# Transformer-like layer on one core: batch 5's second norm is turned by TensorE instead of by DMA, and the drain's orders are rewritten by hand

## The chip, the cores and the metric

One core of a Trainium2 chip runs the whole kernel. The metric is the device time of one execution in microseconds, the median of several runs. In the profile the engines are PE (TensorE: matmuls and transposes), DVE (VectorE), ACT (ScalarE), POOL (GpSimd) and SP (SyncE, which here only orders DMAs). PEld is the loading of PE's stationary operand.

## What is computed

The input x has 8 batches of 512 rows of 256 numbers. The reference, shortened:

```python
def _L0_attn_ref(x, Wq, Wk, Wv, Wo, gn_weight, gn_bias):
    ...
    def step(S, qkv_t):
        S = g * S + k_t[..., :, None] * v_t[..., None, :]
        y_t = jnp.einsum('bhde,bhd->bhe', S, q_t)
    ...
    out = (out - mean) * jax.lax.rsqrt(var + EPS)      # per batch and head
    out = out.reshape(B, L, D) * gn_weight + gn_bias
    return out @ Wo.T
def _L0_ffn_ref(x, weights, scale, bias):
    w = (weights >= 0.0) * 2.0 - 1.0
    y = jnp.einsum('bsi,oi->bso', x, w) * scale + bias
    return jnp.clip(y, -100, 100)
x = x + _L0_attn_ref(_layernorm(x), ...)
x = x + _L0_ffn_ref(_layernorm(x), ...)
```

Per batch: a layer norm, a decayed linear attention over 8 heads, a group norm of its output (the "affine" step below applies it), an output projection, a residual; then a second layer norm, a product with signs, scale, bias, clip, and a second residual.

## The kernel before

The work is cut by batch (0 to 7); a batch is four tiles of 128 rows (numbered 0 to 3, or two "halves" of two tiles). Every engine has its own order of steps, written out by hand as a list of calls at the end of each engine's block; semaphores join the engines. The batches overlap: while batch b is projected, batch b-2 is in its second half. Batches 6 (`LAST - 1`) and 7 (`LAST`) end in a drain, in which no projections of later batches are left to cover waits.

**The group norm.** DVE takes statistics (for batch 7 `last_stats`, L842), joins them (`gn_rows`, L739), PE averages over a head's rows (`head_averages(b, 0)`, L487), DVE forms the deviation (`gn_deviation`, L751 to L755), PE averages again (`head_averages(b, 1)`, L489), DVE adds epsilon (`gn_variance`, tile gve, L760), POOL raises to -1/2. For batch 7 this is `last_deviation_y` (grs_last, L1351), then `last_affine_steps` on DVE (L849 to L855), then `last_norm_y(t)` applies the affine step to tile t out of PSUM into yn_last (DVE L863, ACT L1184), and `last_out(t)` (PE, L552) projects it.

**The second norm.** `residual` (DVE, L775) adds the projection to x and sums rows into sum2; `mean2` (nm, L784); ACT squares (`squares_x1`, L1162); `variance2` (DVE ve, L789); `deviation2` (POOL rs, L1316, nb, L1318); `norm2` (ACT xn2, L1169). The normed rows then have to be turned for PE, in two half-precision parts, high and low. For batches 0 to 5 ACT writes the high part (`copy_hi`, L1176), DVE the low part (`x2_low`, L794), and SP orders two DMA transposes (`transpose_x2`, L292) into x2T; `ffn` (PE, L515) waits for both. For batch 6 PE turns xn2 itself (`late_transposes`, L563, PSUM banks 2 and 3), ACT copies the high part out (`late_hi`, L1205), DVE the low part (`late_low`, L832), and `late_ffn` (L529) follows. `scale_ffn` (L799), `add_bias` (POOL, L1322), `clip` (DVE, L804) and `add_x1` (POOL res, L1327) end a batch.

**Batch 7** has steps of its own by tile: `last_residual` (L871), `last_mean` (L876), `last_square` (ACT, L1192), `last_variance` (L880), `last_deviation` (POOL, L1355), `last_norm` (DVE L890 for tile 0, ACT L1198 for the others), `last_transposes` (PE, L576), `last_turned` (ACT, L1209), `last_ffn` (PE, L589), `last_clip`, `last_sum`, and a store for each tile. Its rows of x are loaded by `load_x1(7)` (SP, L278), which waits until batch 4's second residual is done, since it reuses that buffer.

`spin(n)` (L598) issues n matmuls whose results nobody reads. The orders of the drain, on PE and on DVE:

```python
last_outputs(3); out_projection(6, 0); out_projection(6, 1); spin(4); head_averages(7, 0); spin(3)
head_averages(7, 1); spin(7); ffn(5, 0); ffn(5, 1); spin(2); late_transposes(0); last_out(0)
last_out(1); late_transposes(1); last_out(2); late_ffn(0); last_out(3); late_ffn(1); last_bias(0)
```

## Time and profile before

| | |
|---|---|
| median of 3 runs | 193.53 us (193.42 to 194.6) |
| the profiled execution | 194.89 us |
| its span, first to last instruction | 192.7 us |
| outside the span | 2.19 us |
| PE busy | 180.1 us (93%) |
| DVE busy | 163.2 us (85%) |
| ACT busy | 135.4 us (70%) |
| POOL busy | 91.7 us (48%) |

The span is cut into 40 slices on the profile's page; PE is at 90% or more in nearly all of them and falls to 60 to 80% in the last five. All start times below are microseconds from the span's start. A row's own length includes the tail of an instruction in which the next one already runs.

### The profile page before, as it was taken

How to read it: one execution, taken by the hardware profiler on the slowest of the kernel's cores; microseconds unless marked ns; L12 is line 12 of the kernel's file. 1: busy time of each engine (PE TensorE's matmuls, PEld its weight loads, DVE VectorE, ACT ScalarE, POOL GpSimd, SP SyncE). 2: the span in 40 equal slices, each digit the busy share in tenths (PEclk: the TensorE clock that was granted, in tenths of full speed). 3: DMA queues.
4: the chain of work that ended last, by engine and by line, in shares of the span. 5: the costliest groups of instructions: out<-in, count | busy, mean ns of one | idle time of the engine just before them, and what ended most of it. 6: DMA issues, size and time to landing. Idle time of an engine off the chain costs nothing.

```text
span 192.7 us, 6871 instructions
## 1 busy us (share of the span) xinstructions
PE 180.1 (93%) x2680; PEld 131.2 (68%) x2680; DVE 163.2 (85%) x430; ACT 135.4 (70%) x338; POOL 91.7 (48%) x145
## 2 busy tenths in 40 slices
PE   7779999999999999999999999999999999968883
PEld 2435766857866876794887877678658887637662
DVE  1989997678899969796999876997998999878994
ACT  2367879779698797988377746982979439646460
POOL 3433315525806674220069639333746267646823
PEclk9999999999999999999999999999999999999999
DMA  6986091964119306024003690359744373098026
GB/s 184 360 276 216 3 319 42 170 167 76 46 68 112 112 2 109 9 57 56 3 0 58 55 224 2 60 121 237 166 82 111 111 112 112 0 130 309 11 101 219
DMA packets 40870, 22.20 MB, mean 115 GB/s; under 512 B 26115, under 2 KB 40198, under 8 KB 40838
## 3 DMA queue, kind: packets, MB, share of 16 engines
q1 hardware_dynamic: 40566, 21.51, 47.9%
q8 instruction: 21, 0.34, 0.8%
q10 hardware_dynamic: 272, 0.26, 0.4%
q14 instruction: 11, 0.09, 0.2%
HBM read 11.28 MB, written 4.19 MB: 80 GB/s over the span
## 4 chain that ended last, share of the span: by engine, by line
PE 64%; DVE 15%; DMA 9%; ACT 4%; issue 3%; POOL 1%; SPq 1%; DVEq 0%; ACTq 0%; POOLq 0%
PE ps L370 17%; PE ps L501 8%; PE ps L411 8%; PE ps L387 8%; PE ps L444 5%; DMA x2T<-x2t 5%; PE ps L515 4%; PE ps L452 3%; PE ps L398 3%; DMA xT<-xt 2%; PE ps L425 2%; PE ps L589 2%; DMA xs<-x 2%; PE ps L487 2%; DVE st L992 1%
## 5 line engine op out<-in xcount | busy, mean ns | idle before, releaser
L370 PE MATMUL ps<-xT,w16T 128*128 128x512 f16 x192 | 45.4, 379 | 1.4 <-ACT w16T L1224 0.8
L716 DVE TENSOR_TENSOR probs<-ps,sq 128x1024 f32<-128x1024 f32 x32 | 38.6, 1215 | 3.1 <-PE ps L411 2.9
L370 PEld LDWEIGHTS ps<-xT,w16T 128*128 128x128 f16 x192 | 17.5, 98 | 20.7 <-ACT w16T L1224 2.1
L387 PE MATMUL ps<-w16T,xT 128*128 128x256 f16 x192 | 23.3, 273 | 0.0
L1327 POOL TENSOR_TENSOR res<-f,x 128x512 f32<-128x512 f32 x12 | 16.6, 1389 | 12.2 <-DVE f L804 12.2
L1316 POOL TENSOR_TENSOR rs<-ve,neg_half 128x4 f32<-128x4 f32 x7 | 7.7, 1107 | 28.6 <-DVE ve L789 28.6
L387 PEld LDWEIGHTS ps<-w16T,xT 128*128 128x128 f16 x192 | 18.5, 98 | 3.2 <-issue 0.4
L1169 ACT ACTIVATE xn<-x,nb,rs 128x256 f32<-128x256 f32 x28 | 14.5, 590 | 7.3 <-POOL nb L1318 7.3
L411 PE MATMUL ps<-qT,kT 32*128 32x128 f32 x512 | 18.8, 283 | 0.7 <-DVE kT L705 0.7
L411 PEld LDWEIGHTS ps<-qT,kT 32*128 32x128 f32 x512 | 15.8, 186 | 4.3 <-issue 4.3
L1322 POOL TENSOR_TENSOR f<-f,rows_f 128x512 f32<-128x512 f32 x12 | 15.8, 1321 | 5.1 <-DVE f L799 5.1
L1162 ACT ACTIVATE unread<-x,nm 128x256 f32<-128x256 f32 x28 | 14.0, 500 | 4.7 <-DVE nm L784 4.7
L1296 POOL TENSOR_SCALAR xn<-xs,nm,rs 128x256 f32<-128x256 f32 x28 | 15.6, 568 | 2.8 <-DVE xt L683 2.2
L501 PE MATMUL ps<-wo,yh 128*128 128x256 f16 x112 | 16.8, 272 | 0.0
L444 PE MATMUL ps<-probs,v 128*32 128x128 f32 x480 | 16.2, 275 | 0.0
L1120 ACT COPY v<-ps 128x512 f32<-128x512 f32 x16 | 9.4, 585 | 8.6 <-PE ps L387 8.6
L444 PEld LDWEIGHTS ps<-probs,v 128*32 128x32 f32 x480 | 12.3, 109 | 3.2 <-issue 2.8
L1137 ACT COPY wide_state<-state 32x192 f32<-32x192 f32 x32 | 11.1, 347 | 4.7 <-DVE state L727 4.4
L515 PE MATMUL ps<-wsign,x2T 128*128 128x256 f16 x96 | 12.1, 273 | 1.4 <-DMA x2T<-x2t 1.4
L775 DVE SCALAR_TENSOR_TENSOR x<-ps,out_scale,x 128x256 f32<-128x256 f32 x28 | 12.4, 479 | 0.9 <-PE ps L501 0.7
L733 DVE BATCH_NORM_STATS2 gst<-y 128x6 f32<-128x256 f32 x28 | 10.5, 416 | 2.9 <-ACT y L1143 2.8
L1103 ACT ACTIVATE unread<-xs,nm 128x256 f32<-128x256 f32 x24 | 11.9, 499 | 0.8 <-POOL nm L1278 0.8
(168 smaller groups left out, 399.0 us busy)
## 6 DMA issues: line engine op xcount, KB each, us to landing
x<-x SPq DMA_DIRECT2D x8, 512.0 KB, 4.3
xs<-x SPq DMA_DIRECT2D x7, 512.0 KB, 3.7
res_out<-res SPq DMA_DIRECT2D x6, 512.0 KB, 4.9
dq<-decay_q SPq DMA_DIRECT2D x1, 512.0 KB, 5.6
dk<-decay_k SPq DMA_DIRECT2D x1, 512.0 KB, 7.5
res_out<-res SPq DMA_DIRECT2D x2, 256.0 KB, 2.4
res_out<-fl SPq DMA_DIRECT2D x4, 128.0 KB, 2.0
xs<-x ACTq DMA_DIRECT2D x1, 256.0 KB, 3.7
```

The source lines that it names most:

```text
L370: mm = pe.matmul(ps[:, n, :], w16T[m][:, pw, k, chunk(g)], xT[b % 2][:, px, :, k, :], start=(k == 0 and i == 0), stop=(k == KC - 1 and i = ...
L387: mm = pe.matmul(ps[:, n, j * D:(j + 1) * D], xT[b % 2][:, px, t, k, :], w16T[2][:, pw, k, :], start=(i == 0), stop=(i == 3 * KC - 1))
L411: mm = pe.matmul(ps[:, h, c % 2 * D + g * P:c % 2 * D + (g + 1) * P], kT[b % 2][rows, g, chunk(c)], qT[b % 2][rows, g, chunk(c)], start=Tr ...
L444: mm = pe.matmul(ps[h * DH:(h + 1) * DH, Y + pair, at:at + P], v[b % 2][:, c, g * P + h * DH:g * P + (h + 1) * DH], probs[c][:, h, g, :], ...
L501: mm = pe.matmul(ps[:, n, j * D:(j + 1) * D], (yh, yl)[py][:, k, chunk(t)], wo16[:, pw, k, :], start=(i == 0), stop=(i == 3 * KC - 1))
L515: mm = pe.matmul(ps[:, n, j * D:(j + 1) * D], x2T[:, part, t, k, :], wsign[:, k, :], start=(i == 0), stop=(i == 2 * KC - 1))
L716: dve.tensor_tensor(probs[c][:, :, :, :], ps[:, 0:HG, at:at + D].rearrange("p h (g t) -> p h g t", g=KC), causal.rearrange("p (a e t) -> p ...
L1162: act.activation(unread2[:, j, :], x1[b % 3][:, j, :], ACT.Square, bias=nm2[:, j:j + 1], accum_out=sqr2[:, j:j + 1]).then_inc(sqr2_ok, 1)
L1169: ins = act.activation(xn2[:, j, :], x1[b % 3][:, j, :], ACT.Identity, bias=nb2[:, j:j + 1], scale=rs2[:, j:j + 1])
L1296: ins = pool.tensor_scalar(xn[:, j, :], xs[b % 2][:, j, :], nm1[b % 2][:, j:j + 1], rs1[:, j:j + 1], ALU.add, ALU.mult)
L1322: pool.tensor_tensor(f[:, two(half), :], f[:, two(half), :], by_tile(1), ALU.add).then_inc(bias_ok, 1)
L1327: pool.tensor_tensor(res[b % 2][:, two(half), :], f[:, two(half), :], x1[b % 3][:, two(half), :], ALU.add).then_inc(res_ok, 1)
```

## The change

Batch 5 (`LATE = LAST - 2`) now takes the way of batch 6: PE turns xn2 (bank 2 for both halves, `LATE_T`), ACT and DVE copy the parts out, `ffn(5, half)` waits for them half by half, and the two DMA transposes, `copy_hi(5)` and `x2_low(5)` are gone. Tile 3 of batch 7's affine step goes from DVE to ACT (`LAST_YN`). The drain's orders on PE, DVE, ACT and POOL are rewritten; some spins move, two are added, and some write bank 5 instead of bank 1. On SP `load_x1(7)` follows `load_x1(6)` directly. On ACT, at the start of the kernel, `weight_high(2)` goes ahead of `copy_wT(1, 0)`.

```diff
+        LATE, LATE_T = LAST - 2, [2, 2, 2, 3]
-        LAST_YN = [(yn_dve, 1), (yn_dve, 2), (yn_sb, 15), (yn_dve, 3)]
+        LAST_YN = [(yn_dve, 1), (yn_dve, 2), (yn_sb, 15), (yn_sb, 16)]
...
-            transpose_x2(4); load_x1(6); transpose_x2(5); load_x1(7); store(3); ...
+            transpose_x2(4); load_x1(6); load_x1(7); store(3); ...
...
             def ffn(b, half):
-                pe.wait_ge(x2T_in, 32 * (b + 1))
+                if b < LATE:
+                    pe.wait_ge(x2T_in, 32 * (b + 1))
+                else:
+                    pe.wait_ge(hi_sb, LATE + half + 1)
+                    pe.wait_ge(lo_sb, LATE + half + 1)
...
             def last_out(t):
                 if t > 1:
-                    pe.wait_ge(lo_sb, LAST + t - 2)
+                    pe.wait_ge(lo_sb, LATE + 2 + t - 1)
...
-            def late_transposes(half):
+            def late_transposes(b, half):
+                first = 2 * (b - LATE)
                 pe.wait_ge(masked, NT * B)
-                pe.wait_ge(xn2_ok, 2 * (LAST - 1) + half + 1)
-                if half == 1:
+                if b > LATE or half:
+                    pe.wait_ge(lo_sb, LATE + (2 if b > LATE else 1))
+                if b > LATE and half:
                     pe.wait_ge(*LAST_YN[3])
+                pe.wait_ge(xn2_ok, 2 * b + half + 1)
...
-            last_outputs(3); out_projection(6, 0); out_projection(6, 1); spin(4); head_averages(7, 0); spin(3)
-            head_averages(7, 1); spin(7); ffn(5, 0); ffn(5, 1); spin(2); late_transposes(0); last_out(0)
-            last_out(1); late_transposes(1); last_out(2); late_ffn(0); last_out(3); late_ffn(1); last_bias(0)
-            last_bias(1); last_bias(2); last_bias(3); last_transposes(0); last_transposes(1); last_ffn(0)
+            last_outputs(3); spin(2); out_projection(6, 0); out_projection(6, 1); head_averages(7, 0)
+            late_transposes(5, 0); spin(4); head_averages(7, 1); spin(4); late_transposes(5, 1); ffn(5, 0)
+            last_out(0); last_out(1); ffn(5, 1); spin(2, Y + 1); late_transposes(6, 0); late_transposes(6, 1)
+            spin(3, Y + 1); last_out(2); last_out(3); late_ffn(0); late_ffn(1); last_bias(0); last_bias(1)
+            last_bias(2); last_bias(3); spin(3, Y + 1); last_transposes(0); last_transposes(1); last_ffn(0)
...
-            copy_wT(1, 0)
             weight_high(2)
+            copy_wT(1, 0)
...
-            norm_y(6, 1); norm2(5, 0); norm2(5, 1); copy_hi(5); squares_x1(6, 0); squares_x1(6, 1); last_norm_y(2)
-            norm2(6, 0); norm2(6, 1); late_hi(0); late_hi(1); last_square(0); last_square(1); last_square(2)
+            norm_y(6, 1); norm2(5, 0); norm2(5, 1); late_hi(5, 0); squares_x1(6, 0); late_hi(5, 1); squares_x1(6, 1)
+            last_norm_y(2); last_norm_y(3); norm2(6, 0); norm2(6, 1); late_hi(6, 0); last_square(0); late_hi(6, 1)
...
-            add_x1(4, 0); add_bias(4, 1); add_x1(4, 1); last_deviation_y(); deviation2(6); add_bias(5, 0)
-            add_bias(5, 1); add_x1(5, 0); add_x1(5, 1); last_deviation(0); last_deviation(1); last_sum(0)
+            add_x1(4, 0); add_bias(4, 1); last_deviation_y(); add_x1(4, 1); deviation2(6); add_bias(5, 0)
+            add_bias(5, 1); add_x1(5, 0); last_deviation(0); add_x1(5, 1); last_deviation(1); last_sum(0)
```

The diff leaves out DVE's order and the steps' other waits. DVE, from batch 7's statistics on, in the kernel before (gst_last is their tile, x2t the low part for the DMA, gve the variance, yn_last the affine step's result):

```order
254 L842 BN_STATS gst_last<-ps 128x6 x8
255 L775 SCALAR_TENSOR_TENSOR x_0,sum<-ps,out_scale,x_0 128x256 x2
256 L794 TENSOR_TENSOR x2t<-xn,x2t 128x1024
257 L739 BN_AGGR gmv<-gst_last 128x2 x2
258 L784 TENSOR_SCALAR nm<-sum 128x2
259 L804 TENSOR_SCALAR f<-f 128x512
260 L743 TENSOR_TENSOR gm<-gmv,unscale_v 128x2
261 L744 TENSOR_TENSOR gv<-gmv,unscale_v 128x2
262 L751 TENSOR_TENSOR gdev<-ps,gm 128x2
```

And in the changed kernel, DVE from the same place (L845 is `late_low`, L787 `residual`, L796 `mean2`):

```order
254 L855 BN_STATS gst_last<-ps 128x6 x8
255 L751 BN_AGGR gmv<-gst_last 128x2 x2
256 L755 TENSOR_TENSOR gm<-gmv,unscale_v 128x2
257 L756 TENSOR_TENSOR gv<-gmv,unscale_v 128x2
258 L787 SCALAR_TENSOR_TENSOR x_0,sum<-ps,out_scale,x_0 128x256 x2
259 L763 TENSOR_TENSOR gdev<-ps,gm 128x2
260 L764 COPY gmean<-ps 128x2
261 L767 SCALAR_TENSOR_TENSOR gz<-gdev,gv 128x1 x2
262 L816 TENSOR_SCALAR f<-f 128x512
263 L772 TENSOR_SCALAR gve<-ps 128x2
264 L845 TENSOR_TENSOR x2T<-ps,x2T 128x512
265 L787 SCALAR_TENSOR_TENSOR x_0,sum<-ps,out_scale,x_0 128x256 x2
```

The joining of batch 7's statistics moved ahead of the residuals of batch 6, and the low part of batch 5 behind gve.

PE, from the second head average to the projections of batch 7's tiles, in the kernel before (L598 spins, L515 and L529 the sign products of batches 5 and 6, L563 transposes, L552 `last_out`):

```order
202 L489 MATMUL ps<-gz,sq 128x2
203 L598 MATMUL ps<-w16T 128x512 x7
204 L515 MATMUL ps<-wsign,x2T 128x256 x16
205 L598 MATMUL ps<-w16T 128x512 x2
206 L563 MATMUL ps<-sq,xn 128x128 x4
207 L552 MATMUL ps<-wo,yn_last 128x256 x4
208 L563 MATMUL ps<-sq,xn 128x128 x4
209 L552 MATMUL ps<-wo,yn_last 128x256 x2
210 L529 MATMUL ps<-wsign,x2T 128x256 x8
211 L552 MATMUL ps<-wo,yn_last 128x256 x2
212 L529 MATMUL ps<-wsign,x2T 128x256 x8
```

And in the changed kernel, where the same steps are L492, L609, L522, L536, L573 and L559:

```order
203 L492 MATMUL ps<-gz,sq 128x2
204 L609 MATMUL ps<-w16T 128x512 x4
205 L573 MATMUL ps<-sq,xn 128x128 x4
206 L522 MATMUL ps<-wsign,x2T 128x256 x8
207 L559 MATMUL ps<-wo,yn_last 128x256 x4
208 L522 MATMUL ps<-wsign,x2T 128x256 x8
209 L609 MATMUL ps<-w16T 128x512 x2
210 L573 MATMUL ps<-sq,xn 128x128 x8
211 L609 MATMUL ps<-w16T 128x512 x3
212 L559 MATMUL ps<-wo,yn_last 128x256 x4
213 L536 MATMUL ps<-wsign,x2T 128x256 x16
```

`last_out(2)` and `last_out(3)` now stand together ahead of both halves of batch 6's sign product, where one half stood between them.

## Rows read from the trace of the kernel before

**Rows 1.** Chain of waits, the drain: start us, us, what

```profile
169.02 4.83 DMA x2T<-x2t
173.99 1.05 PE ps L515 x8
```

**Rows 2.** PE in order of time: start us, us, what [idle before <-releaser]

```profile
164.57 0.60 PE L501 MATMUL ps<-wo,yh 128*128 128x256 f16 x4
...
167.18 1.03 PE L598 MATMUL ps<-w16T 128*128 128x512 f16 x4
169.37 0.58 PE L487 MATMUL ps<-gmv,avg_v 128*128 128x1 f32 x4 [1.16 <-DVE gmv L739]
...
171.21 0.35 PE L489 MATMUL ps<-gz,sq 128*128 128x2 f32 x2 [0.59 <-DVE gz L755]
...
176.16 0.60 PE L563 MATMUL ps<-sq,xn 128*128 128x128 f32 x4
...
180.00 1.04 PE L529 MATMUL ps<-wsign,x2T 128*128 128x256 f16 x8
181.41 1.10 PE L552 MATMUL ps<-wo,yn_last 128*128 128x256 f32 x4 [0.37 <-issue]
...
184.30 0.63 PE L576 MATMUL ps<-sq,xn 128*128 128x128 f32 x4 [0.38 <-DVE xn L890]
```

**Rows 3.** DVE in order of time

```profile
164.34 1.67 DVE L842 BATCH_NORM_STATS2 gst_last<-ps 128x6 f32<-128x128 f32 x8
...
168.85 0.38 DVE L739 BATCH_NORM_AGGREGATE gmv<-gst_last 128x2 f32<-128x24 f32 x2
...
170.18 0.88 DVE L755 SCALAR_TENSOR_TENSOR gz<-gdev,gv 128x1 f32<-128x1 f32 x2
...
171.98 0.15 DVE L760 TENSOR_SCALAR gve<-ps 128x2 f32<-128x2 f32 x1
...
173.31 0.17 DVE L789 TENSOR_SCALAR ve<-sqr 128x4 f32<-128x4 f32 x1
173.42 0.73 DVE L863 TENSOR_SCALAR yn_last<-ps,gscale_last,gbias_last 128x128 f32<-128x128 f32 x2
...
180.63 0.68 DVE L832 TENSOR_TENSOR x2T<-ps,x2T 128x512 f16<-128x512 f32 x1
...
183.75 0.41 DVE L890 TENSOR_SCALAR xn<-x,nm,rs 128x256 f32<-128x256 f32 x1
```

**Rows 4.** DVE's clip, all twelve: ns min/median/max, first and last start

```profile
L804 DVE TENSOR_SCALAR f<-f x12: 408/418/1309, 102.7 to 179.3; 128x512 f32<-128x512 f32 x12
```

**Rows 5.** ACT in order of time

```profile
172.11 0.51 ACT L1162 ACTIVATE unread<-x,nm 128x256 f32<-128x256 f32 x1 [1.74 <-DVE nm L784]
...
174.88 2.08 ACT L1169 ACTIVATE xn<-x,nb,rs 128x256 f32<-128x256 f32 x4 [0.65 <-POOL nb L1318]
176.87 0.56 ACT L1205 CAST x2T<-ps 128x512 f16<-128x512 f32 x1
```

**Rows 6.** POOL in order of time

```profile
169.65 1.27 POOL L1327 TENSOR_TENSOR res<-f,x 128x512 f32<-128x512 f32 x1 [2.72 <-DVE f L804]
172.22 0.71 POOL L1351 TENSOR_TENSOR grs_last<-gve,neg_half 128x2 f32<-128x2 f32 x1 [1.30 <-DVE gve L760]
...
179.04 1.27 POOL L1327 TENSOR_TENSOR res<-f,x 128x512 f32<-128x512 f32 x1
```

**Rows 7.** SP's order of `load_x1(7)`, and the landing of the five loads from 80 us on

```profile
170.94 0.37 SPq L278 DMA_DIRECT2D x<-x  x1
...
DMA to landing us min/median/max: 3.5/3.8/5.8
```

**Rows 8.** The start of the kernel, DVE and POOL

```profile
14.47 0.88 DVE L980 SCALAR_TENSOR_TENSOR w<-wn,rowinv,w 128x256 f16<-128x256 f32 x2 [0.47 <-ACT w L1219]
...
21.78 0.23 POOL L1278 TENSOR_SCALAR nm<-sum 128x4 f32<-128x4 f32 x1 [2.09 <-ACT unread L1084]
```

**Rows 9.** The drain, in one stretch: us, busy (x instructions) by engine, PEclk, DMA share, GB/s

```profile
164.60:184.30 19.70, 16.17 (x110) 11.37 (x107) 16.87 (x65) 11.89 (x30) 11.38 (x11) 1.00 0.56 133
```

More of the change, by code:

```diff
@@ L306, in store_late @@
                 sp.wait_ge(*LATE_RES[half])
-                sp.dma_start(out_v[LAST - 1][:, two(half), :], res[0][:, two(half), :]).then_inc(stored[0], 16)
+                sp.dma_start(out_v[LAST - 1][:, two(half), :],
+                             res[0][:, two(half), :]).then_inc(stored[0], 16)
             def store_last(t):
@@ L522, in late_ffn @@
                 n = bank(f"F{half}", LAST - 1, ffn_sb, 2 * (LAST - 1) + half + 1)
-                pe.wait_ge(hi_sb, LAST + half)
-                pe.wait_ge(lo_sb, LAST + half)
+                pe.wait_ge(hi_sb, LATE + 2 + half + 1)
+                pe.wait_ge(lo_sb, LATE + 2 + half + 1)
                 for j in range(2):
@@ L826, in late_norm_y, with late_low @@
                                   ALU.add).then_inc(yn_dve, 1)
-            def late_low(half):
-                dve.wait_ge(hi_sb, LAST + half)
+            def late_low(b, half):
+                first = 2 * (b - LATE)
+                dve.wait_ge(hi_sb, LATE + first + half + 1)
                 if half == 0:
-                    dve.wait_ge(ffn_ps, 2 * (LAST - 1))
-                dve.tensor_tensor(x2T[:, 1, two(half), :, :].rearrange("p j k t -> p (j k t)"), ps[:, 2 + half, :],
+                    dve.wait_ge(ffn_ps, 2 * b)
+                dve.tensor_tensor(x2T[:, 1, two(half), :, :].rearrange("p j k t -> p (j k t)"), ps[:, LATE_T[first + half], :],
                                   x2T[:, 0, two(half), :, :].rearrange("p j k t -> p (j k t)"),
@@ L1166, in norm2 @@
                 act.wait_ge(nb2_ok, b + 1)
-                need(act, lo_sb, b)
+                if b <= LATE:
+                    need(act, lo_sb, b)
+                else:
+                    act.wait_ge(x2T_ps, 2)
                 for j in range(2 * half, 2 * half + 2):
@@ L1196, in last_norm, with late_hi @@
                 act.wait_ge(nb3_ok, t // 2 + 1)
-                act.wait_ge(x2T_ps, 2)
+                act.wait_ge(x2T_ps, 4)
                 act.activation(xn2[:, t, :], x1[LAST % 3][:, t, :], ACT.Identity, bias=nb3[:, t:t + 1],
                                scale=rs3[:, t:t + 1]).then_inc(x2_act, 1)
-            def late_hi(half):
-                act.wait_ge(x2T_ps, half + 1)
+            def late_hi(b, half):
+                first = 2 * (b - LATE)
+                act.wait_ge(x2T_ps, first + half + 1)
                 if half == 0:
-                    act.wait_ge(ffn_ps, 2 * (LAST - 1))
-                act.copy(x2T[:, 0, two(half), :, :].rearrange("p j k t -> p (j k t)"), ps[:, 2 + half, :]).then_inc(hi_sb, 1)
+                    act.wait_ge(ffn_ps, 2 * b)
+                act.copy(x2T[:, 0, two(half), :, :].rearrange("p j k t -> p (j k t)"),
+                         ps[:, LATE_T[first + half], :]).then_inc(hi_sb, 1)
             def last_turned(t):
-                act.wait_ge(x2T_ps, 2 + t + 1)
+                act.wait_ge(x2T_ps, 4 + t + 1)
                 act.copy(turned[:, t, :, :], ps[:, Y + t % 2, 0:D].rearrange("p (k t) -> p k t", k=KC)).then_inc(turned_act, 1)
@@ L1241, in _ @@
             copy_wT(0, 1)
+            weight_high(2)
             copy_wT(1, 0)
-            weight_high(2)
             copy_wT(1, 1)
```

29 lines of the change are left out of this document (15 added, 14 removed).

## The prediction

> **What bounds the kernel now.** I read the 40 slices first: PE is full from slice 4 to slice 35, so until about 168 us PE's queue sets the time. Then I read the chain of waits backwards from its end, and last the four engines' rows of the drain side by side. The chain goes through the DMA transpose of batch 5: 4.83 us of transfer [rows 1], behind which PE's sign product starts at 173.99. That looks like the price to be won. But PE shows what the transfer really costs there: the product stands behind seven spins and waited 0.89 us, and PE also waited 1.16 and 0.59 us for DVE's group norm of batch 7 [rows 2]. The end is set by batch 7's chain: its last norm on DVE at 183.75 [rows 3], its transposes at 184.30 [rows 2], and behind these a queue of PE work that is the same in both kernels. So the question is one number: when can PE start batch 7's first transposes, before 184.30 or after?
>
> **The common starting point.** Up to 164.57, where batch 6's projection starts [rows 2], no engine's order is changed but for the swap at the start. From there I lay the new orders out by hand with the durations of the rows.
>
> **Group norm of batch 7, earlier.** Its statistics end at 166.01 (164.34 and 1.67) and were joined only at 168.85, behind residuals and the low part for the DMA [rows 3]. Now they are joined at once, by 166.4. PE gets two spins first: four take 1.03, two about 0.43 without the tail, so the projections, 2.61 long (164.57 to 167.18), end at 167.6 [rows 2]. The first head average starts there, not at 169.37: 1.75 earlier. gz started 0.81 behind it (169.37 to 170.18) and lasts 0.88 [rows 3]: 168.43 to 169.31. The second average follows 0.15 later, as before (171.06 to 171.21), takes 0.35, and gve comes at 169.85, against 171.98: **2.1 us earlier**. The four spins and the first transposes lie beside gz and cost nothing: 167.62 + 0.44 + 0.44 + 0.86 is 169.4.
>
> **Affine step.** POOL raises gve from 170.1 to 170.8 (0.24 behind, 0.71 long, [rows 6]). DVE however has batch 5's low part (0.61 without tail, [rows 3]), two residuals and two means in front, 1.6 us, and reaches the affine steps at 171.5. From POOL's result to the first tile took 0.49 (172.93 to 173.42), so tile 0 starts at 172.05, against 173.42, and ends at 172.8. Of the 2.1 us 1.4 are left. Tile 1 follows at once, where it stood behind the scaling of batch 5 and so behind the DMA. `last_out(0)` starts at 172.9.
>
> **Batch 5 by PE.** Its norm is ready at 166.6, the first half is turned at 168.1, the second at 170.75 (it waits for the low part of the first), the first sign product runs at 171.2, the second at 174.65. No DMA, no wait of 0.89 us. What it adds, 8 transposes (four take 0.60 with the tail, [rows 2]; 0.44 without), stands where PE spun. ACT's copy and DVE's low part cost what they did (two of 0.56 and of 0.69, for one each over the double width).
>
> **Batch 6's norm, later.** Its squares on ACT need the means, which DVE now forms at 171.4, behind batch 5's low part; before, the first half's squares were done by then. ACT then does four squares of 0.51 [rows 5] with a copy of 0.5 between, until 174.1, so DVE's ve comes at 174.15, against 173.31: **0.84 later**. ve to norm is 1.57 (173.31 to 174.88), the norm 2.08 [rows 3, 5]: 175.7 to 177.8. Tile 3's affine step on ACT (0.7) fits into ACT's gap from 174.8 to 175.7, so moving it costs nothing; were that gap gone it would cost those 0.7 us in this chain. The high part of the first half runs at 177.7 to 178.3, the low part to 179.0, `last_out(2)` at 179.15. A square of batch 7 stands before the second high part: 179.3; low part to 180.0; `last_out(3)` at 180.15. It was at 181.41 [rows 2], since DVE sat in a clip of 1.31 us [rows 4] and PE had a sign product in between. That is **1.26 earlier**.
>
> **The last join.** Both halves of batch 6's sign product now come behind `last_out(3)`, so the first ends at 182.03 (181.0 and 1.04), against 181.04 (180.00 and 1.04) [rows 2]: 1.0 later. DVE's queue has its scaling (0.61), its bias (0.7 with the wait for the scaling) and the shift ahead of batch 7's first norm: 182.06 + 0.61 + 0.11 + 0.6 + 0.07 is 183.45, against 183.75 [rows 3]. PE follows 0.55 behind DVE's start, as before: 184.0, against 184.30. The three new spins end at 183.9 and fit just ahead. **The drain gives 0.3 us.** Everything else that was won ends up as waiting for batch 6.
>
> **The start.** DVE waited 0.47 us for ACT's weight, which now comes first [rows 8], and PE's first scores can start up to 0.5 earlier. But POOL's second half of the next norm waits for ACT's row sums until 21.78 [rows 8], and these do not move; PE's transposes need it at 23.1, where they started at 23.2. So 0.1 us, between 0 and 0.5.
>
> **Sum.** 0.3 and 0.1 are 0.4 us. The profiled execution took 194.89 us, 192.7 of it span; it would take 194.5, with a span of 192.3. It lies 1.36 above the median of the runs, which I put down to no place in the program, so the median would be 193.53 - 0.4, or 193.1. One per cent, 1.9 us, is about what a measurement of this kernel can tell from no change. The sum of some thirty small steps may be off by 0.8 each way: its own range is 192.3 to 193.9.
>
> **Load and port.** A wait is put under new load. `load_x1(7)` waits for POOL's last residual of batch 4, which moved behind grs_last: it ran at 169.65 [rows 6] and now runs 170.8 to 172.05, so SP orders the load at 172.05, against 170.94 [rows 7]. The landing is not shown for this order; loads took 3.5 to 5.8, median 3.8 [rows 7], and with nothing ahead in the queue I take the median: 175.85. Batch 7's first residual, which could start at 174.95, waits for it, and with it what stands behind it on DVE (0.4, the second scaling 0.6, a residual and two means, 0.7) until 177.6. That still lies ahead of 178.3, where batch 6's high part is ready. The slack is 0.7.
>
> The second thing is a clip. Eleven of the twelve took about 0.42, one 1.31 [rows 4]: it started at 179.28 while POOL's residual ran from 179.04 to 180.31 [rows 6], and ended 0.28 behind it. In the new order the clip of batch 5's first half stands at 178.9, between the two low parts of batch 6, and POOL's bias for the second half ends at 178.35 in my layout, 0.6 ahead. The Trainium skill, SBUF — State Buffer, section Who interferes with whom, says that such a VectorE instruction in a two-port mode and a GpSimd instruction share a pair of ports, and that the one which issues second is blocked until the first is done. The trace's 1.31 us agrees. By the rows without that rule a late bias costs nothing and the sum stays 193.1; with it, a bias that is still running holds the second low part by up to 0.9, and the sum is 194.0.
>
> **Rivals.**
>
> *A, the load and the clip together: slower.* If the load takes 5.8 us it lands at 177.85. The low part of the first half moves from 178.3 to 179.5; POOL's bias comes at 179.0 to 180.3; the clip starts at 180.1 and is held until 180.55; the second low part ends at 181.2, against 180.0, and `last_out(3)` and all behind it are 1.2 later. That is 0.8 slower than before, 194.3. It decides from a landing more than 4.5 us behind the order. For it: one load of five took 5.8, and the order is late now. Against it: nothing stands ahead in the queue. Chance 0.15.
>
> *B, the early group norm carries through: faster.* If batch 6's norm is not last (means or squares run before I think, so that ve is at 173.3 or sooner), the 2.1 us of gve stay: PE would start the last transposes near 182.2 and the median be 191.4. For it: PE waits less at every stage. Against it: ACT's squares cannot start before DVE's means, and DVE's list puts these behind a step that waits for ACT. Chance 0.12.
>
> *C, the new spins and the late sign product bind: no gain.* Two spins at 165 push every step of the group norm, three stand directly ahead of batch 7's transposes, and the first sign product of batch 6 is 1.0 late. If DVE reaches batch 7's first norm 0.4 later than in my layout, for instance through a second held clip (the one of the second half, which starts at 180.8 just as POOL's residual ends), the drain gives nothing: 193.6 to 194.0. Chance 0.18.
>
> **How the numbers follow.** The forecast, 193.1, gets 0.55. C adds 0.18, A 0.15, B 0.12. The range takes in A's 194.3 with some room and stops short of B's 191.4: 191.8 to 194.6. Faster by over 1% (below 191.6) is most of B: 0.12. Slower by over 1% (above 195.5) needs A with a longer landing or a step that I missed: 0.05. Within 1%: 0.83.
>
> **What the profile of the changed kernel would show.** gve near 169.85 and the first affine tile near 172.05; batch 6's ve at 174.15, later than 173.31; a wait of PE for ACT's norm of about 1 us ahead of the transposes of batch 6, and one of 0.9 us ahead of `last_out(0)`; DVE waiting for the load until 175.9 and then for batch 6's high part; no clip of 1.3 us; PE's last transposes at 184.0; DVE's wait of 0.47 us at the start gone. The granted clock should stay at its upper level, since it was 1.00 over the whole drain [rows 9], through a wait of 1.16 us [rows 2]. The prediction is wrong if batch 6's ve comes before 173.3, if the load lands after 176.6, or if the start of the kernel moves PE by more than 0.1 us.

## The result, and what the profile after shows

The changed kernel takes 195.39 us (median of 14, 194.87 to 196.82), the kernel before 194.12 in the same session (median of 14, 193.25 to 195.34): a ratio of 1.0063, interval 1.0038 to 1.0088. It is slower, by less than one per cent. The forecast was 193.1, with a range of 191.8 to 194.6; the time measured lies 0.8 above the range. Below, the upper clock of PE is 2.4 GHz and the lower 1.2; a run's mean granted clock is given as a share of the upper.

The whole drain of the changed kernel, as one stretch (the columns are those of [rows 9]):

```profile
164.60:184.40 19.80, 17.40 (x117) 12.30 (x115) 16.14 (x62) 11.85 (x33) 11.05 (x12) 1.00 0.26 83
```

PE is busier than before (17.40 us against 16.17), the DMA share is halved, and the last transposes come no sooner. PE in order of time, to be laid beside [rows 2]:

```profile
164.45 0.61 PE L609 MATMUL ps<-w16T 128*128 128x512 f16 x2
164.89 0.60 PE L504 MATMUL ps<-wo,yh 128*128 128x256 f16 x4
...
167.51 0.50 PE L490 MATMUL ps<-gmv,avg_v 128*128 128x1 f32 x4
167.88 0.63 PE L573 MATMUL ps<-sq,xn 128*128 128x128 f32 x4
...
170.40 0.63 PE L573 MATMUL ps<-sq,xn 128*128 128x128 f32 x4
170.87 1.04 PE L522 MATMUL ps<-wsign,x2T 128*128 128x256 f16 x8
173.18 1.96 PE L559 MATMUL ps<-wo,yn_last 128*128 128x256 f32 x8 [1.28 <-DVE yn_last L876]
...
177.19 0.63 PE L573 MATMUL ps<-sq,xn 128*128 128x128 f32 x4 [0.74 <-ACT xn L1185]
178.18 0.63 PE L573 MATMUL ps<-sq,xn 128*128 128x128 f32 x4 [0.35 <-ACT xn L1185]
...
184.38 0.72 PE L587 MATMUL ps<-sq,xn 128*128 128x128 f32 x4
```

The first average stands at 167.51 (forecast 167.6), batch 5's two halves are turned at 168.5 and 171.0 (168.1 and 170.75), its first sign product starts at 170.87 (171.2). `last_out(0)` waits 1.28 us for the affine tile, batch 6's transposes 0.74 for ACT's norm. The last transposes are at 184.38; 184.0 was forecast. DVE in order of time, for [rows 3]:

```profile
169.53 0.16 DVE L772 TENSOR_SCALAR gve<-ps 128x2 f32<-128x2 f32 x1 [0.59 <-PE ps L492]
...
171.02 0.79 DVE L796 TENSOR_SCALAR nm<-sum 128x2 f32<-128x2 f32 x2
...
172.30 1.57 DVE L876 TENSOR_SCALAR yn_last<-ps,gscale_last,gbias_last 128x128 f32<-128x128 f32 x4
173.79 0.68 DVE L845 TENSOR_TENSOR x2T<-ps,x2T 128x512 f16<-128x512 f32 x1
174.38 0.16 DVE L801 TENSOR_SCALAR ve<-sqr 128x4 f32<-128x4 f32 x1
...
175.66 0.48 DVE L884 SCALAR_TENSOR_TENSOR x<-ps,out_scale_raw,x 128x256 f32<-128x256 f32 x1 [0.53 <-DMA x<-x]
```

gve comes at 169.53 (forecast 169.85), the affine tile at 172.30 (172.05), ve of batch 6 at 174.38 (174.15), the residual behind the load at 175.66 (175.9). One row is out of line: the two means took 0.79 us. Beside them POOL ran this:

```profile
170.45 1.27 POOL L1345 TENSOR_TENSOR res<-f,x 128x512 f32<-128x512 f32 x1
```

It ends at 171.72, the means at 171.81. The other thing is behind the drain: what SP waited for there, in us in total, times, longest.

```profile
SPq L342 <- DMA res_out<-fl: 2.0, 1, 2.0
...
SPq L314 <- DVE fl L917: 0.4, 1, 0.4
SPq L40 <- PEq L40: 0.2, 1, 0.2
```

The last of the four stores is ordered 0.4 us after its data is there; in the kernel before it follows at once. The wait for the last landing (L342) is 2.0 us; in the kernel before it is 1.4:

```profile
SPq L339 <- DMA res_out<-fl: 1.4, 1, 1.4
```

So against the profiled execution of before, the layout was met within 0.4 us at the last transposes. That explains little of the 2.3 us between 193.1 and 195.39. The cause had to be sought in the kernel before as well.

### The profile page after: what moved, and what is told of

It reads as the page before. It is cut to its first block, busy times and chain, and to the rows that moved or that the text cites. A ratio compares the mean times of both kernels' runs of the same rounds, so it can differ in the third digit from the quotient of the medians.

```text
span 193.6 us, 6897 instructions
## 1 busy us (share of the span) xinstructions
PE 181.1 (94%) x2690; PEld 131.8 (68%) x2690; DVE 162.7 (84%) x429; ACT 135.8 (70%) x341; POOL 92.3 (48%) x145
## 4 chain that ended last, share of the span: by engine, by line
PE 78%; DVE 7%; DMA 6%; ACT 4%; issue 2%; POOL 1%; SPq 1%; ACTq 0%; DVEq 0%; POOLq 0%
PE ps L373 21%; PE ps L504 8%; PE ps L390 8%; PE ps L414 7%; PE ps L447 7%; PE ps L522 5%; DMA x2T<-x2t 5%; PE ps L455 4%; PE ps L401 3%; PE ps L559 2%; PE ps L428 2%; PE ps L600 2%; DMA xs<-x 2%; PE ps L490 2%; PE ps L609 1%
## 5 line engine op out<-in xcount | busy, mean ns | idle before, releaser
L414 PE MATMUL ps<-qT,kT 32*128 32x128 f32 x512 | 18.8, 283 | 0.1
L787 DVE SCALAR_TENSOR_TENSOR x<-ps,out_scale,x 128x256 f32<-128x256 f32 x28 | 12.4, 479 | 0.8 <-PE ps L504 0.7
L522 PE MATMUL ps<-wsign,x2T 128*128 128x256 f16 x96 | 12.3, 273 | 0.7 <-DMA x2T<-x2t 0.5
```

Of the source, the lines that this page charges most:

```text
L414: mm = pe.matmul(ps[:, h, c % 2 * D + g * P:c % 2 * D + (g + 1) * P], kT[b % 2][rows, g, chunk(c)], qT[b % 2][rows, g, chunk(c)], start=Tr ...
L522: mm = pe.matmul(ps[:, n, j * D:(j + 1) * D], x2T[:, part, t, k, :], wsign[:, k, :], start=(i == 0), stop=(i == 2 * KC - 1))
```

## The experiments

There are eighteen of them, in five sessions; each ratio is to the kernel before on the same chip in its own session. The kernel before has 123 runs beside them. Its own runs at the upper clock have medians of 193.5 to 193.8 from session to session.

**The kernel before, again** (no edit).

> The kernel before once more, unchanged, for a second trace and for what the measurement calls no change. Theory T (transfer): the profiled execution of before, 1.36 us above its median, was one in which the DMA transposes of batch 5 landed late (4.83 us behind their order); usual executions have them about 1.3 us sooner, so that the kernel before is really 1.3 us shorter than the trace from which I worked. Then a second trace shows a span near 191.3 with a landing of 3.5 us, or again 192.7 with 4.8. Theory S (start): the spread comes from the loads at the start or the steady part; then the drain, from 164.57 to the end, is 28.1 us long in this trace too and the start of the drain lies elsewhere. Theory E (end): it comes from the last stores. Ratio to before 1.000 within 0.004.

194.43 us, ratio 1.0026 [0.9998, 1.0055], profiled at 193.38. Its twelve runs fall apart: seven at 194.38 and above, three at 193.24 to 193.38. In its trace the pair of DMA transposes lands in 3.3 us, where the profiled execution of before had 4.8 to 5.2, and the span is 191.2 us against 192.7: what theory T forecast. So a kernel can stand at 1.003 of itself, and the profiled execution on which the prediction was built (194.89) is one kind out of several.

**The swap at the start, undone and alone.** In the changed kernel without it, and in the kernel before with it:

```diff
-            weight_high(2)
             copy_wT(1, 0)
+            weight_high(2)
             copy_wT(1, 1)
```

> The changed kernel with ACT's two steps at the start back in the old order. My prediction's term for the swap was a gain of 0.1 us (0 to 0.5), so this would be 0.1 to 0.4 us slower than the changed kernel, ratio to before 1.007 to 1.009. Rival: the swap shifts the steady part against the loads and costs what was lost; then this comes back to 1.000 to 1.002 and the drain is no slower than before.

> The kernel before with only ACT's swap at the start. If the swap is worth what the trace says (the drain's first projection started at 164.45 behind two spins, so 0.3 to 0.5 us earlier), ratio 0.998 to 0.999. Rival: it moves a transfer against another and costs up to 1 us, ratio 1.005.

Without it 194.98, ratio 1.0052 [1.0023, 1.0081]; alone 194.20, 1.0007 [0.9978, 1.0036]. In the traces of the kernel before and its variants batch 6's projection starts anywhere from 164.0 to 164.7 us (164.10 with the swap), in those of the changed kernel and its variants with two spins ahead at 164.8 to 165.0 (164.84 without the swap). The swap is worth nothing that can be measured, near the 0.1 us of the forecast. In the kernel before with the swap the pair landed late, as in [rows 1].

**Batch 6's means and variance earlier**, in the changed kernel, on DVE:

```diff
-            ... residual(6, 1); gn_deviation(7); ... residual(6, 3); mean2(6, 0); mean2(6, 1)
-            last_affine_steps(); last_norm_y(0); last_norm_y(1); late_low(5, 1); variance2(6); ...
+            ... residual(6, 1); mean2(6, 0); gn_deviation(7); ... residual(6, 3); mean2(6, 1)
+            last_affine_steps(); last_norm_y(0); variance2(6); last_norm_y(1); late_low(5, 1); ...
```

> The changed kernel with the first mean of batch 6 formed right after its two residuals on DVE, ahead of the deviation, and its variance between the first two affine tiles. My theory is that batch 6's norm is what took the early group norm's gain: ve at 174.38, against 173.31 before. Expected: ve near 173.1, norm near 174.7 in place of 175.96, batch 7's last transposes about 1.2 us earlier, time 1.0 to 1.3 us below the changed kernel, ratio to before 0.999 to 1.001. Rival: the end is held by the load of batch 7's rows (landing at 175.6) or by PE's own queue with the new spins; then it gains under 0.3 us and DVE shows a longer wait for the load.

194.02, ratio 1.0012 [0.9987, 1.0037]. ve of batch 6 moved from 174.38 to 172.83, its transposes from 177.19 to 176.15, the last transposes from 184.38 to 183.25. Batch 6's norm is what the changed order delays, as the prediction said; taking the delay back gives 1.1 us of the end, not the 2.1 of rival B: from 176.15 to the last transposes PE waits only once, for 0.29 us.

**As many instructions in SyncE's stream as before** (five waits that are met at once, in the changed kernel). Its trace holds three instructions of SP fewer than that of the kernel before; with the five waits the two have as many. The expectation speaks of three waits; five went in.

```diff
-            transpose_x2(4); load_x1(6); load_x1(7); store(3)
+            transpose_x2(4); load_x1(6)
+            for _ in range(5):
+                sp.wait_ge(ffn_ps, 2)
+            load_x1(7); store(3)
```

> The changed kernel with SP's queue brought back to the 88 instructions of before (85 in the changed one) by three waits that are already met, ahead of the last load of x. In the traces of before the first of the four last stores is ordered 0.27 us after its data and the fourth 0.03; in the changed kernel the fourth is 0.39 late and the first 0.02. Theory: one place in SP's instruction stream costs 0.3 to 0.4 us, and taking three instructions out moved it from the first of these stores to the last, where nothing hides it. Then here the fourth is again ordered 0.03 behind its data, and the time falls by 0.3 to 0.4 us against the changed kernel: ratio to before 1.003 to 1.005. Rival: the fourth was late because its data came just after SP looked; then it stays 0.4 late and the ratio stays 1.0065.

195.34, ratio 1.0049 [1.0018, 1.0080]. In its trace the fourth store is ordered with its data, where the changed kernel's waited 0.4 us. SP's waits there:

```profile
SPq L345 <- DMA res_out<-fl: 1.6, 1, 1.6
SPq L314 <- POOL fl L1368: 0.2, 1, 0.2
SPq L40 <- PEq L40: 0.2, 1, 0.2
```

The wait for `fl` of DVE is gone. In its place the first of the four stores is ordered 0.28 us after its data (188.56, 188.84), as in the kernel before (0.27). The wait for the last landing is 1.6 us instead of 2.0, but it is 1.6 also in the changed kernel without the swap, whose fourth store is late; so that part is not the waits' doing. The time alone does not resolve the 0.4 us (1.0049 against 1.0063).

**The load behind the DMA transposes**, in the kernel before: `transpose_x2(5); sp.wait_ge(x2T_in, 32 * 6); load_x1(7)`.

> The kernel before, in which SP orders batch 7's load of x only when the two transposes of batch 5 have landed. The times of before fall into two groups, 193.0 to 193.7 and 194.4 to 195.0, and its traces show the pair landing in 3.3 us in one (span 191.2) and in 5.0 in the others, with a hole of 1.5 us in the DMA traffic. Theory L: the load, ordered while the pair is in flight, makes the hole; then the upper group vanishes, the pair lands in 3.3 us and the median is 193.3 to 193.6. Theory N: the hole is there without the load; then both groups stay, a little later each, since the load is ordered 1.5 us later.

193.90, ratio 0.9981 [0.9944, 1.0018]. Four of its twelve runs are still at 194.36 or more: the order of the load does not remove the upper times. Two of the four have a lower mean clock, and its trace met an early landing (3.2 us), so it does not tell whether the late landing is gone.

**The turn alone**: batch 5's second norm by PE, the other orders of the kernel before kept.

```diff
-            ... out_projection(6, 1); spin(4); head_averages(7, 0); spin(3)
+            ... out_projection(6, 1); late_transposes(5, 0); spin(4); head_averages(7, 0); late_transposes(5, 1); spin(3)
```

> The kernel before with only batch 5 turned by PE: its halves' low parts where the low part for the DMA stood and behind the deviation, its transposes around the first head average, nothing else moved, no new spins, no swap, tile 3 still on DVE. If the transposes' landing is what makes the two groups of before, the times are in one group, between 193.0 and 193.9, ratio 0.996 to 0.999 (median of before 193.65 with both groups). If turning by PE itself costs, because of 8 transposes and two waits between three engines, it is 194.4 or more, ratio above 1.003.

196.03, ratio 1.0068 [1.0037, 1.0098]. It measures my placing as much as the turn: the low part on DVE stands ahead of the joining of the statistics and waits for PE and ACT, so gmv comes at 169.0. What it shows is that the turn in this placing pays nothing, even where it takes the transfer out of the drain; a better placing was not tried alone. Some 0.45 us of the loss lie outside the span, which I cannot explain: 2.7 us there in the median, where the kernel before has 2.25.

**The first norm of batch 7 ahead of a bias**, on top of the means earlier, and with three of the four new groups of spins left out:

```diff
-            ... scale_ffn(6, 0); late_bias(0); last_shift(0); last_norm(0)
+            ... scale_ffn(6, 0); last_shift(0); last_norm(0); late_bias(0)
```

> The version with the early mean (194.02) with batch 7's first norm on DVE ahead of batch 6's bias (0.8 us in the chain there), and without three groups of the new spins (ahead of batch 6's projection, of its transposes, and of batch 7's transposes; the three ahead of the tiles' projections stay). In that trace the chain ran over the spins and over the bias. Expected: the first norm 0.7 us earlier by the bias, 0.3 to 0.4 by the spins, time 1.0 us less: 193.0, ratio 0.995 to 0.998. If the chain has another branch close by (the second tile's norm on ACT, or PE's clock falls without spins), the gain is under 0.4.

193.55, ratio 0.9951 [0.9924, 0.9979]: half a per cent faster than the kernel before. The last transposes come at 182.11. The two edits were made together, so how much each gives is not shown.

**POOL's last residual of batch 4 where it was**, in the changed kernel: `add_x1(4, 1)` ahead of `last_deviation_y()`.

> The changed kernel with one pair of GpSimd's tasks as the kernel before has it: the last residual of batch 4 ahead of tile 3's deviation, not behind it. In the trace of the changed kernel the two small means ahead of the affine steps took 0.79 us in all while GpSimd's residual ran beside them. Theory 1 (the means were held by that residual): they take about 0.3 again, everything from the first affine tile on comes 0.4 to 0.5 earlier, last transposes at 183.9 to 184.0 rather than 184.38, ratio to the kernel before about 1.004. Theory 2 (GpSimd's next task holds them as well, or another wait takes the place): no change against the changed kernel, 1.005 to 1.008.

195.03, ratio 1.0033 [1.0006, 1.0060]. Theory 1 holds: the residual now runs from 169.16, ahead of the group norm's power, and the means take 0.29 us.

```profile
171.17 0.29 DVE L796 TENSOR_SCALAR nm<-sum 128x2 f32<-128x2 f32 x2
```

The last transposes follow at 184.01, where they were at 184.38. The Trainium skill, SBUF — State Buffer, section Who interferes with whom, states that `tensor_scalar` can enter a two-port mode and then contend with GpSimd for the shared ports, and that the one that issues first holds them for the whole instruction. The two rows agree (0.79 us beside the residual, 0.29 without); they are of 128x2, where I had weighed the rule for the 128x512 clips alone.

**The affine tile alone**, in the kernel before: `last_norm_y(3)` on ACT, not DVE.

> The kernel before with the one affine tile moved to ScalarE, and nothing else. My prediction put the move at 0.84 us less for VectorE in the drain, of which the end kept 0.3. Theory 1: batch 6's norm waits for the pair of DMA transposes and for the load in this kernel, so at most 0.3 is kept: 0.997 to 1.000. Theory 2: ScalarE's extra operation of 0.73 us lies ahead of batch 6's norm and of the high parts, on the path to batch 6's PE transposes: 1.001 to 1.004. The two groups of times of the kernel before, 1.3 apart, should both be there, since the pair of DMA transposes of batch 5 is still in its drain.

194.94, ratio 1.0000 [0.9966, 1.0034]. It costs and gains nothing, as forecast, and its runs have the same two groups as those of the kernel before. (The expectation misquotes the prediction: the 0.84 us there is the delay of batch 6's variance, and the move itself was put at nothing.)

**Without the new spins**, in the changed kernel (the two at the projection, two and three around batch 6's transposes, three ahead of the last transposes).

> The changed kernel without the groups of spins that it has at batch 6's projection, ahead of batch 6's PE transposes, ahead of the last tiles' projections and ahead of the last transposes. Theory 1 (what these spins cost: PE was held 0.65 and 0.75 us by spins on the chain that ended last): 0.3 to 0.5 less than the changed kernel, ratio to the kernel before 1.003 to 1.005. Theory 2 (they keep the clock up): the granted clock falls below 2.4 GHz inside the drain and the end is later, 1.008 or more. Theory 3 (spins only fill waits that another engine ends): as the changed kernel, 1.006.

196.05, ratio 1.0058 [1.0026, 1.0090]. By the ratio it is no different from the changed kernel. But its twelve runs are of two kinds: five have a mean granted clock of 0.997 to 1.0 and take 194.67 to 195.45, seven have 0.987 to 0.991 and take 196.05 to 196.72. Without the spins the kernel is 0.6 us faster where the clock holds (medians 194.80 and 195.39, of two sessions; in the traces the last transposes come 19.5 us behind the first step of the drain, against 19.9), and in seven of twelve the clock does not hold. The kernel before splits likewise: 79 of its 123 runs lie at 0.997 to 1.0 (median 193.65), 44 at 0.988 to 0.991 (194.56 to 195.66, median 195.11). Of the changed kernel's 14 runs none does: theirs is 0.994 to 1.0. A mean of 0.995 need not cost anything, since it counts the time behind the last matmul too: in the profiled execution of the changed kernel the clock is 1.00 up to 191 us and lower only behind that.

**The best order**: the eighth kernel with the edits of the ninth and the fifth.

> The kernel of the eighth experiment (0.9951 of the kernel before) with GpSimd's pair of tasks in the order of the kernel before, and with as many instructions in SyncE's stream as the kernel before has (88, five of them waits that are met at once). Theory: the two parts add, up to 0.4 from the last of the four last stores being ordered at once and up to 0.4 from the means: 192.8 to 193.4, ratio 0.991 to 0.994. Rival: each of the two is hidden behind another wait in this order, and the ratio stays at 0.995.

192.91, ratio 0.9913 [0.9879, 0.9947], six runs from 192.54 to 193.29. Last transposes at 181.58, no wait of SP for the fourth store's data. By their ratios it is 1.5% faster than the changed kernel.

**Four more traces**, two of the kernel before and two of the changed kernel without its new spins.

> The kernel before, unchanged, for one more trace. Of its 99 timed runs so far 39 have a mean granted clock of 0.988 to 0.991 and take 194.56 to 195.66 us; 60 have 0.997 to 1.0, and of these 12 take over 194.1. Theory 1 (the clock): in an execution of the first kind TensorE's granted clock is at its lower level for 3.5 to 4.6 us before the last matmul, in the drain, where PE work sets the end, and costs about 1.4 us; the pair of DMA transposes of batch 5 may land in 3.2 us all the same. Theory 2 (the landing): these executions are those in which the pair lands in 4.8 us or more, and PE waits for it; the lower clock is what an idle PE gets behind that. An execution at a clock of 1.0 and under 194 us should show a landing of 3.2 under both.

> The changed kernel without its new groups of spins, unchanged from the eleventh experiment, for one more trace: 7 of its 12 runs had a mean granted clock of 0.987 to 0.991 and took 196.05 to 196.72, 5 had 0.997 to 1.0 and took 194.67 to 195.45. It has no DMA transposes in its drain, so only the clock can split its runs. Theory 1: in an execution of the first kind the granted clock falls to 1.2 GHz in the drain, behind a stretch in which PE does little between batch 6's projection and the last tiles' projections, and the matmuls there take up to twice as long. Theory 2: the fall comes only behind the last matmul and costs nothing, and something else splits the times.

> As for the thirteenth run: the kernel before once more, so that an execution of each kind is seen.

> As for the fourteenth run: the changed kernel without its new spins once more, so that an execution of each kind is seen.

They took 193.40, 194.33, 195.42 and 194.46 us, the third with a mean clock of 0.989. That one is the kernel before. Its stretches of 1 us, columns as in [rows 9]:

```profile
170.00:171.00 1.00, 0.49 (x3) 0.00 (x0) 1.00 (x5) 0.25 (x2) 0.80 (x1) 1.00 1.00 186
171.00:172.00 1.00, 0.91 (x5) 0.56 (x6) 0.97 (x7) 0.02 (x1) 0.00 (x0) 0.87 0.59 114
172.00:173.00 1.00, 1.00 (x4) 0.30 (x3) 0.25 (x4) 1.00 (x4) 0.71 (x1) 0.50 0.67 138
173.00:174.00 1.00, 1.00 (x4) 0.43 (x3) 0.96 (x5) 0.78 (x3) 0.57 (x1) 0.50 0.88 276
174.00:175.00 1.00, 1.00 (x7) 0.68 (x5) 0.03 (x1) 0.35 (x2) 0.64 (x2) 0.50 1.09 384
175.00:176.00 1.00, 1.00 (x10) 0.85 (x9) 0.44 (x1) 1.00 (x3) 0.00 (x0) 0.92 1.09 385
```

The third column from the right is the granted clock: for some 3.4 us it is 0.50, which is 1.2 GHz. PE there, with what it did before:

```profile
169.25 0.58 PE L487 MATMUL ps<-gmv,avg_v 128*128 128x1 f32 x4 [0.90 <-DVE gmv L739]
169.69 0.81 PE L598 MATMUL ps<-w16T 128*128 128x512 f16 x3
171.09 0.35 PE L489 MATMUL ps<-gz,sq 128*128 128x2 f32 x2 [0.59 <-DVE gz L755]
171.30 2.75 PE L598 MATMUL ps<-w16T 128*128 128x512 f16 x7
173.84 2.56 PE L515 MATMUL ps<-wsign,x2T 128*128 128x256 f16 x16
```

And the other execution of the kernel before, in which the clock stayed up:

```profile
168.71 0.58 PE L487 MATMUL ps<-gmv,avg_v 128*128 128x1 f32 x4 [1.05 <-DVE gmv L739]
169.14 0.81 PE L598 MATMUL ps<-w16T 128*128 128x512 f16 x3
170.54 0.35 PE L489 MATMUL ps<-gz,sq 128*128 128x2 f32 x2 [0.59 <-DVE gz L755]
170.76 1.67 PE L598 MATMUL ps<-w16T 128*128 128x512 f16 x7
172.27 1.91 PE L515 MATMUL ps<-wsign,x2T 128*128 128x256 f16 x16
...
175.44 0.63 PE L563 MATMUL ps<-sq,xn 128*128 128x128 f32 x4 [0.83 <-ACT xn L1169]
...
182.79 0.63 PE L576 MATMUL ps<-sq,xn 128*128 128x128 f32 x4 [0.38 <-DVE xn L890]
```

Waits of the same size stand ahead in both, and the first experiment's trace has the very same 0.90 and 0.59 us at a clock of 1.00: the waits alone do not decide whether an execution falls. The seven spins take 2.75 us at the lower level and 1.67 at the upper, the sign products 2.56 and 1.91; the spins start 0.54 later, the sign products 1.57, and the last transposes 2.0 (184.81). Of the 2.0, 0.7 are there before the clock falls, at batch 6's projection (164.69 and 163.99), which leaves 1.3 to what the clock did. In both the pair of DMA transposes lands in 3.2 us, here of the execution at the lower clock:

```profile
x2T<-x2t SPq DMA_TRANSPOSE x2, 3.2
```

In the profiled execution of before, at the upper clock throughout, they landed in 4.8 and more, and in the trace with the swap alone likewise:

```profile
x2T<-x2t SPq DMA_TRANSPOSE x2, 5.0
```

What a late landing costs is read from the start of batch 6's projection, since that start itself moves by 0.7 us from trace to trace. From there the last transposes come 19.73 us later in both traces with a late landing (19.73 is 184.30 less 164.57), 18.65 to 18.88 in the six at the upper clock with an early one, and 20.12 in the one at the lower clock. So the landing costs about 1.0 us and the lower clock about 1.4. Most of this passes through DVE's second clip of batch 5. In [rows 4] it took 1.31 us, held by POOL's residual; in the execution at 193.40, where all of batch 5 comes earlier, it meets only the residual's end:

```profile
178.38 0.55 DVE L804 TENSOR_SCALAR f<-f 128x512 f32<-128x512 f32 x1
```

In the other trace with a late landing and in the one at the lower clock it takes 1.32. Batch 6's norm is not delayed: it starts 10.3 us behind the projection's start in [rows 5] and 10.2 in the execution at 193.40.

So the kernel before has three kinds of execution: at the upper clock about 193.6 us with an early landing and 194.4 with a late one, and 195.1 at the lower clock. The profiled 194.89 is of the second kind, with a late start of the drain besides. The two traces without the new spins both met the upper clock.

**More spins and fewer spins in the kernel before**, the test of it:

```diff
-            out_projection(6, 1); spin(4); head_averages(7, 0); spin(3)
+            out_projection(6, 1); spin(8); head_averages(7, 0); spin(5)
```

and `spin(4)` left out for the second.

> The kernel before with eight spins for four behind batch 6's projection and five for three between the two averages of the last batch. They fill the 0.9 to 1.05 and 0.59 us in which PE waits there for VectorE; nothing else changes. In the fifteenth run the granted clock fell at 171.9, behind these two waits, and the seven spins and the matmuls on batch 5's signs behind it took 4.1 us to 175.5 instead of 2.5. Theory 1 (the clock falls when PE does too little in this stretch): no run at a mean clock of 0.988 to 0.991 in twelve (about 5 for the kernel before), the upper group gone but for the late landings (194.4 to 194.9), median at 193.5 to 193.8, ratio 0.996 to 0.998. Theory 2 (the fall comes from something else, such as what the chip does outside this kernel): as many low runs as the kernel before, ratio 1.000. Theory 3 (spins hold the averages): 0.2 or more later in every run.

> The kernel before without the four spins behind batch 6's projection, so that PE stands for 1.9 us rather than 1.0 ahead of the average over heads; the averages themselves wait for VectorE in both. Theory 1: the clock falls in nearly every run (mean 0.987 to 0.992), earlier by up to 1 us or for longer, times of 194.6 to 195.7 throughout, ratio 1.003 to 1.008. Theory 2: the share of low runs stays at about four in ten, ratio 1.000.

With more, all twelve runs are at the upper clock, within 193.24 to 193.94: 193.51, ratio 0.9975 [0.9952, 0.9998]. With fewer, eleven of twelve are at the lower: 195.04, ratio 1.0055 [1.0029, 1.0081]; the twelfth took 193.61. In that session 5 of the kernel before's 23 runs were low. Theory 1 holds: none of 12, 5 of 23, 11 of 12, with nothing changed but the spins. How much PE does in this stretch sets how often the clock falls. The step from 5 of 23 to none of 12 could by itself be chance; the step to 11 of 12 could not. The spins that fill a wait cost nothing: 193.51 against 193.49 for the kernel before's runs at the upper clock in that session. With fewer spins the trace met the one run at the upper clock, so where the clock fell in the others was not seen.

## Why the prediction was wrong

**The step that failed is the base.** The text put the 1.36 us between the profiled execution and the median of the runs "down to no place in the program", and took it off the forecast too. Most of it had a place. The pair of transposes had landed in 4.8 to 5.2 us, and by way of the held clip the last transposes were about 1.0 us later than they are with an early landing. The other 0.4 us were there when the drain began (164.57 against 163.99 in the execution at 193.40). The gain of 0.3 us was reckoned against this execution, late landing and held clip included: of `last_out(3)` the text says "It was at 181.41 [rows 2], since DVE sat in a clip of 1.31 us". Against an execution with an early landing the same layout is about 0.7 us later, not 0.3 earlier. The changed kernel has no such transfer. Its median lies 0.40 below its profile (195.39 and 195.79), where 1.36 were taken off. That is 1.0 of the 2.3 us.

**The rest, 1.3 us, is two missized terms and a part without an owner.** The means were taken at their usual length, in a sum of 1.6 us for what DVE has ahead of the affine steps; held by POOL they took 0.79 instead of 0.29, and the ninth run gives 0.4 of that back at the last transposes. SP's last order, which the sum held unchanged, comes 0.4 us late; that this reaches the median is likely, but the fifth run does not resolve it. Some 0.5 us are left. In the profile they are the last landing, for which SP waited 2.0 us instead of 1.4, but the other traces of the changed kernel and its variants have 1.5 to 1.7; the start of the drain, which moves by as much, may have a share.

**The mechanism, step by step.** gve 2.1 us earlier: it came 2.4 earlier (171.98 and 169.53). The affine tile at 172.05: 172.30. Batch 6's norm later, to 174.15 for ve: 174.38, and that this eats the gain of the group norm is shown by the fourth run. The load with 0.7 us of slack: met, DVE still waits 1.19 us for batch 6's high part behind it. So none of the signs of being wrong that the prediction named came true in the drain; what failed, the base, was not among them. Rival A did not occur, no clip was held; rival C named the new spins, which cost 0.4 to 0.6 us at the upper clock, but not what held the means. How much was lost is seen beside the execution at 193.40, counted from the drain's first step (the two spins at 164.45 in the changed kernel, the projection at 163.99 in the other): batch 6's variance comes 9.9 us behind it instead of 8.6, and the last transposes 19.9 instead of 18.8. So the order is worse by 1.1 us in the drain and 0.4 behind it. By the medians the changed kernel is slower than the kernel before at the upper clock by 1.7 us (195.39 against 193.65), a loss that the profiled execution hid in part.

**Why the ratio is still only 1.0063.** The kernel before loses some 1.5 us in 44 of 123 runs to the clock, and about 0.9 in the 13 runs at the upper clock that took over 194.1 (their mean is 194.4, that of the 66 below 193.6); the changed kernel, with eight more transposes and two more spins in PE's queue, loses the first in none of 14. A change that is 1.7 us worse where both run at the upper clock looks 1.3 us worse by the medians.

**The clock.** The prediction said that it "should stay at its upper level, since it was 1.00 over the whole drain". For the changed kernel that came true. As a reading it was wrong: one execution at 1.00 does not show that the waits of 1.16 and 0.59 us in [rows 2] are safe.

**What stays open.** Why the pair lands late in some executions. Only two traces show it, both with a hole of 1 us or more in the DMA traffic while the pair is in flight; the attempt to separate the load from it met an early landing in its trace, and one of its runs at the upper clock took 195.34, longer than any of the kernel before at that clock. That the landing's cost passes through the held clip is read from the rows; no run moved the clip alone. That the 13 slower runs at the upper clock are late landings is argued from these traces, not shown for each. Which of the changed kernel's groups of spins keeps its clock up was narrowed only so far: without three of the four, in the eighth and twelfth kernels, whose variance comes earlier too, none of 18 runs was low; without all four, 7 of 12 were. With the turn alone, and none of the new spins, none of 12 was low either: there the eight transposes stand between the old spins. No trace shows where the clock falls in the kernel without the new spins.

## What to carry to other kernels

Before a trace is used as the base of a sum, lay it beside the times of all runs: where they form groups, find out which group the trace belongs to and what makes the groups, because a change can remove one of them and be slower all the same. Read the mean granted clock of every timed run, not only the profile's row; where some runs are low, fill PE's waits with spins and count the low runs, which took one edit here and brought twelve runs to within 0.7 us. And when an order is written anew, compare each engine's position with the cleanest execution there is, counted from a step that both share: here the one step that moved later (batch 6's variance) cost more than all that moved earlier gave.

## What the runs showed of the hardware

- The granted clock fell to 1.2 GHz behind waits of PE of 0.90 and 0.59 us with seven operations between, and stayed there for 3.4 us while PE was fully busy for most of it. Another execution with the same two waits stayed at 2.4 GHz. Of the 123 executions of that program 44 have the lower mean clock that goes with the fall; the place is seen in one trace. With the spins of the first wait left out (it is 1.93 us in the one trace) the mean was low in 11 of 12, with both waits filled in 0 of 12.
- Two DMA transposes of one queue landed in 3.2 to 3.3 us (seven traces) or in 4.8 to 5.2 (two traces). The late ones are one of four traces of the kernel before and the one with the swap at the start.
- Two operations of 128x2 on DVE took 0.79 us beside POOL's residual and 0.29 without it; moving the residual gave the difference back.
- Five waits that are met at once, in SP's stream, brought the order of the store at 190 us forward by 0.4 us and put the first of the four stores back by 0.3. What in the stream does it was not tried further.
